# Gathered expert rows in four buffers, and the transposes of the next tile placed ahead of the first layer

### What does this kernel compute?

```python
def _L1_ffn_ref(x, W1, b1, W2, b2, W3, b3, Wg, bg):    # 8 experts, top 2, D = 256, H = 512
    gate_weights = softmax(x @ Wg + bg)
    topv, topi = top_k(gate_weights, 2)
    h = gelu(einsum('bsd,ndh->bnsh', x, W1) + b1)      # layer 1
    h = gelu(einsum('bnsh,nhf->bnsf', h, W2) + b2)     # layer 2
    eo = einsum('bnsf,nfd->bnsd', h, W3) + b3          # layer 3
    comb = sum(one_hot(topi) * topv)                   # only the two chosen experts count
    return einsum('bnsd,bsn->bsd', eo, comb)
```

### Which lines change?

The gathered rows have four buffers in place of two, each with its own semaphore, and the gather for tile i+4 stands ahead of the scatter of tile i-2. In TensorE's program the transposes of tile i+1 move from behind layer 1 of tile i to ahead of it. The loop's step counts in fours instead of twos, and semaphores of a finished phase are used again for six of the expert phase's signals, with their earlier count added. The matmuls, the copies and the sizes of the transfers are the same.

```diff
-        xt = sb("ex_rows", [P, 2, 2 * D], F16)
+        XR = 4
+        xt = sb("ex_rows", [P, XR, 2 * D], F16)
...
-        loaded = [sig("ex_rows_loaded_even"), sig("ex_rows_loaded_odd")]
+        loaded = [sig(f"ex_rows_loaded{n}") for n in range(XR)]
...
-        wready = [sig(f"ex_w{n}_ready") for n in (1, 2, 3)]
-        layer = [sig(f"ex_layer{n}_done") for n in (1, 2, 3)]
+        wready = [sig(f"ex_w{n}_ready", again=True) for n in (1, 2, 3)]
+        layer = [sig(f"ex_layer{n}_done", again=True) for n in (1, 2, 3)]
...
-            for i in range(-2, N + 2):
-                if i + 2 < N:
-                    if i >= 0:
-                        pool.wait_ge(tdone.sem, tdone.at(i + 1))
-                    pool.indirect_dma_start(out=xt[:, i % 2, :], out_offset=None, in_=a["moe_rows"][:, :],
-                                            in_offset=bass.IndirectOffsetOnAxis(ap=m.slot_token[:, i + 2:i + 3], axis=0)
-                                            ).then_inc(loaded[i % 2].sem, 16)
+            for i in range(-XR, N + 2):
+                t = i + XR
+                if t < N:
+                    if t >= XR:
+                        pool.wait_ge(tdone.sem, tdone.at(t - XR + 1))
+                    pool.indirect_dma_start(out=xt[:, t % XR, :], out_offset=None, in_=a["moe_rows"][:, :],
+                                            in_offset=bass.IndirectOffsetOnAxis(ap=m.slot_token[:, t:t + 1], axis=0)
+                                            ).then_inc(loaded[t % XR].sem, 16)
...
-            def transposes(i, par, half):
-
-                o = 1 - par
-                if due((half + 1 + par) * 16):
-                    pe.wait_ge(loaded[o].sem, loaded[o].at((half + 1 + par) * 16))
-                if due(i):
-                    pe.wait_ge(yready.sem, yready.at(i))
-                bank = ps[:, o, :].bitcast(F16)
+            def transposes(t, u, fours):
+
+                pe.wait_ge(loaded[u].sem, loaded[u].at((fours + 1) * 16))
+                if due(t - 1):
+                    pe.wait_ge(yready.sem, yready.at(t - 1))
+                bank = ps[:, u % 2, :].bitcast(F16)
                 for c in range(2 * KD):
-                    last = pe.transpose(bank[:, c * P:(c + 1) * P], xt[:, o, c * P:(c + 1) * P], m.ident16[:])
+                    last = pe.transpose(bank[:, c * P:(c + 1) * P], xt[:, u, c * P:(c + 1) * P], m.ident16[:])
                 last.then_inc(tdone.sem, 1)
...
-            def body(i, par, half, stage):
+            def body(i, u, fours, stage):
+                par = u % 2
+                if stage(1):
+                    transposes(i + 1, (u + 1) % XR, fours + (u + 1) // XR)
                 if stage(0):
                     pe.wait_ge(yready.sem, yready.at(i + 1))
                     pe.wait_ge(wready[0].sem, wready[0].at(i + 1))
                     if due(i - 1):
                         pe.wait_ge(gelu[0].sem, gelu[0].at(i - 1))
                     wide(ps[:, 2 + par, :], views[par][0], yT[:, par], KD, layer[0])
-                if stage(1):
-                    transposes(i, par, half)
...
-            transposes(-1, 1, -1)
+            transposes(0, 0, 0)
             run(pe, body)
```

More of the change, by code:

```diff
@@ L59, with __init__ @@
 class Signal:
-    def __init__(self, sem):
-        self.sem, self.past, self.links = sem, 0, 0
+    def __init__(self, sem, past=0):
+        self.sem, self.past, self.links = sem, past, 0
     def at(self, n):
@@ L289, in quantize_phase @@
         chain.phase_over(chain.links)
+        for name, total in (("q_loaded", 80), ("q_cleared", 3), ("q_summed", 2), ("q_total", 1), ("q_quantized", 2),
+                            ("q_transposed", 4), ("q_copied", 4)):
+            sig.retire(name, total)
 def ffn_phase(nc, m, a, sig, experts=False, begun=False):
@@ L1337, in peeled @@
             def peeled(i):
-                body(i, i % 2, i // 2, lambda o: 0 <= i + o < N)
+                body(i, i % UNROLL, i // UNROLL, lambda o: 0 <= i + o < N)
             for i in range(FIRST):
@@ L1342, in run @@
                 for u in range(UNROLL):
-                    body(j * UNROLL + (FIRST + u), u % 2, j * (UNROLL // 2) + (FIRST + u) // 2, lambda o: True)
+                    body(j * UNROLL + (FIRST + u), u, j + FIRST // UNROLL, lambda o: True)
             for i in range(FIRST + UNROLL * OUTER, N + 2):
@@ L1499, in body @@
                         dve.wait_ge(layer[2].sem, layer[2].at(i - 1))
-                    if not isinstance(half, int) or half > 1:
-                        dve.wait_ge(stored[par].sem, stored[par].at((half - 1) * 16))
+                    earlier = fours * (UNROLL // 2) + u // 2 - 1
+                    if due(earlier):
+                        dve.wait_ge(stored[par].sem, stored[par].at(earlier * 16))
                     v.scalar_tensor_tensor(out=eo[:, par, :], in0=ps[:, 6 + par, 0:D], scalar=1.0 / WS,
@@ L1508, in expert_phase @@
         b3_loaded.phase_over(16 * NE)
+        for n in range(XR):
+            loaded[n].phase_over(16 * ((N + XR - 1 - n) // XR))
         for par in range(2):
-            loaded[par].phase_over(16 * ((N + 1 - par) // 2))
             stored[par].phase_over(16 * ((N + 1 - par) // 2))
@@ L1970, in macaron, with sig, retire @@
         sems = {}
-        def sig(name):
+        spent = []
+        def sig(name, again=False):
             if name not in sems:
-                sems[name] = Signal(ctx.enter_context(nc.semaphore(name)))
+                if again and spent:
+                    sems[name] = Signal(*spent.pop())
+                else:
+                    sems[name] = Signal(ctx.enter_context(nc.semaphore(name)))
             return sems[name]
+        def retire(name, total):
+            spent.append((sems[name].sem, total))
+        sig.retire = retire
         m = Memory()
```

### What did one profiled run look like?

How to read it: one execution, slowest core, us unless ns; L and a number is a source line. 1 busy time by engine, 2 the same in 40 slices (tenths; PEclk the granted TensorE clock), 3 DMA queues, 4 the chain that set the end, 5 groups by cost and what they waited for, 6 DMA issues and landing times. The chain is left out here.

```text
span 1579.7 us, 32733 instructions
## 1 busy us (share of the span) xinstructions
PE 1201.6 (76%) x11892; PEld 831.8 (53%) x11892; DVE 1161.8 (74%) x2338; ACT 671.2 (42%) x1532; POOL 566.8 (36%) x759
## 2 busy tenths in 40 slices
PE   2786659999998765538999993888888328999991
PEld 1453424444443533327988881444444228888881
DVE  7656766777772578777888774999899576788774
ACT  1452115666667365525555551111111124565550
POOL 6313410000000266413444442565657412544440
PEclk9997889999999887859999996999999658999996
DMA  4001840343300144312111113101110011111115
GB/s 148 1 1 40 132 109 10 52 56 47 42 2 1 58 134 137 104 54 65 47 40 45 41 41 117 41 27 37 31 34 14 16 59 47 44 43 43 43 41 170
DMA packets 63555, 87.58 MB, mean 55 GB/s; under 512 B 10658, under 2 KB 43490, under 8 KB 63330
## 3 DMA queue, kind: packets, MB, share of 16 engines
q1 hardware_dynamic: 53794, 63.77, 16.2%
q0 software_dynamic: 7488, 20.46, 4.1%
q10 hardware_dynamic: 2176, 2.10, 0.4%
HBM read 63.29 MB, written 22.81 MB: 55 GB/s over the span
## 5 line engine op out<-in xcount | busy, mean ns | idle before, releaser
L1432 ACT ACTIVATE ex_gelu<-ps,ex_biases 128x128 f32<-128x128 f32 x624 | 178.4, 369 | 202.5 <-PE ps L1389 202.5
L838 DVE TENSOR_REDUCE at_max_pieces<-ps 128x1 f32<-128x512 f32 (+3 forms) x384 | 189.9, 550 | 65.6 <-PE ps L686 50.3
L1389 PE MATMUL ps<-ex_gelu_parts,ex_weights 128*128 128x128 f16 x3744 | 223.2, 220 | 0.0
L820 ACT ACTIVATE expert_weights<-ps 128x512 f32<-128x512 f32 (+3 forms) x384 | 173.1, 491 | 114.1 <-PE ps L699 75.6
L1389 PEld LDWEIGHTS ps<-ex_gelu_parts,ex_weights 128*128 128x128 f16 x3744 | 213.5, 98 | 0.0
L1467 DVE COPY ex_weights<-expert_weights 128x2048 f16 (+1 forms) x234 | 199.8, 881 | 0.7 <-issue 0.7
L1365 POOL DMA_INDIRECT moe_out<-ex_out,slot_outputs x78 | 88.9, 1140 | 238.1 <-DVE ex_out L1502 238.1
L1359 POOL DMA_INDIRECT ex_rows<-moe_rows,slot_tokens x78 | 129.9, 1665 | 96.7 <-POOLq L1054 59.7
L150 POOL TENSOR_TENSOR newton<-rstd 128x4 f32<-128x4 f32 x36 | 10.5, 293 | 385.9 <-DVE rstd L144 383.9
L683 PE MATMUL ps<-expert_weights 96*128 96x512 bf16 (+3 forms) x384 | 117.9, 337 | 23.3 <-DVE at_max_pieces L838 16.0
L1389 PE MATMUL ps<-ex_yT,ex_weights 128*128 128x128 f16 x1872 | 121.2, 223 | 15.9 <-DVE ex_yT L1477 15.5
(11 more groups left out here) (249 smaller groups left out, 2198.6 us busy)
## 6 DMA issues: line engine op xcount, KB each, us to landing
ew_raw<-in_L_ffn_W SPq DMA_DIRECT2D x32, 512.0 KB, 3.7
expert_weights<-qk_parts SPq DMA_DIRECT2D x96, 128.0 KB, 6.8
qk_parts<-pr_parts SPq DMA_DIRECT2D x16, 384.0 KB, 2.5
moe_rows<-rt_rows SPq DMA_DIRECT2D x8, 512.0 KB, 3.0
re_expert_rows<-moe_out SPq DMA_DIRECT2D x16, 256.0 KB, 2.7
re_rotation<-in_c_rotation SPq DMA_DIRECT2D x16, 256.0 KB, 2.6
co_rows<-moe_out SPq DMA_DIRECT2D x16, 256.0 KB, 4.8
w_natural<-in_L_ffn_w SPq DMA_DIRECT2D x2, 1024.0 KB, 7.8
```

What stands on the lines that cost most here:

```text
L820: nc.scalar.activation(E[:, (s * NU + u) % 2, hh, j * P:GW], ps[:, SB + n % NSB, j * P:GW], ACT.Exp, scale=HD ** -0.5).then_inc(ex.sem, 1)
L838: nc.vector.tensor_reduce(mx[:, s % 2, hh * BT + i, bk:bk + 1], ps[:, max_bank(c), 0:width(pieces[n])], AX.X, ALU.max).then_inc(mxd.sem, 1)
L1389: last = pe.matmul(bank[:, mo * P:(mo + 1) * P], w[:, pw, k, mo * P:(mo + 1) * P], act[:, pa, k, :], start=(k == 0 and n == 0), stop=(k == ...
L1432: last = nc.scalar.activation(g32[:, n, c, :], bank[:, c * P:(c + 1) * P], ACT.Gelu, bias=bb[:, par, n, c:c + 1], scale=scale)
```

### How fast was the old version?

| what | value |
|---|---|
| timed runs: median (lowest to highest) | 1577.99 us (1577.02 to 1582.92) |
| profiled execution: span of the core (its own time is not recorded apart from the span) | 1579.7 us |
| mean granted TensorE clock, share of full | 0.900 |
| PE busy over the span | 1201.6 us (76%) |
| DVE busy over the span | 1161.8 us (74%) |
| ACT busy over the span | 671.2 us (42%) |
| POOL busy over the span | 566.8 us (36%) |
| first and last layer-1 matmul of the first expert phase | 715.9 and 942.8 us |
| last layer-1 matmul of the second expert phase | 1535.4 us |

### What was expected?

The prediction took TensorE and VectorE, both nearly full and waiting for each other in turn, to bound the expert phases. It summed 11 + 7 - 2 = 16 us, from 1578 to 1562 us, range 1556 to 1573.

### What happened to the run time?

Run time went down by 0.99%.

| what | before | changed |
|---|---|---|
| timed runs: median (lowest to highest) | 1578.51 us (1577.02 to 1582.92) | 1566.61 us (1558.97 to 1568.08) |
| ratio, 95% interval | | 0.9901 [0.9877, 0.9925] |
| profiled execution: span | 1579.7 us | 1564.3 us (its time 1566.1 us) |
| mean granted TensorE clock | 0.900 | 0.899 |
| first expert phase, first to last yT copy | 715.4 to 940.6: 225.2 us | 714.5 to 932.2: 217.7 us |

A ratio of 0.9901 is 0.99% of 1578.5 us less, or 15.6 us; its interval goes from 11.8 to 19.4 us. The two expert phases are shorter by 7.5 + 7.6 = 15.1 us in the traces, so nearly the whole difference of the spans (15.4 us) lies in them.

What follows compares the result with a forecast made beforehand.

Steps and rivals of the forecast that it cites:

- The gather term: Ahead of the transposes in both expert phases: four buffers remove TensorE's wait for gathered rows, up to 11.7 us, 11 counted.
- The transposes' term: Between yT copy and layer 2: 0.23 us of transposes move into TensorE's wait for yT, at most 14.7 us, 7 counted.
- The cost at the start of a phase: First tile of each expert phase: layer 1 stands behind the second gather, costing 1 to 2 us per phase.
- VectorE as the next limit: Expert phases: VectorE limits next, with only 0.30 x 78 = 23 us of waits for ScalarE to gain.
- ceiling of 26 us: Both expert phases: the most the change could save, up to 11.7 us from the gather and 14.7 us from the transposes.
- The strongest case against: Expert phases: VectorE's copy order sets the step, savings only lengthen the yT wait; about 1580 us; within 0.5% 0.16, slower 0.04.

### Why was the prediction right in its sum and wrong in its parts?

**The sum.** Forecast were 16 us less, 1562 us, from 1556 to 1573 us; the measured ratio of 0.9901 [0.9877, 0.9925] is 15.6 us less than 1578.5 us, and the median was 1566.6 us. Both lie in the range, and the direction was right. The main cause is shown by the parts run alone: the buffers take away TensorE's wait for the gathered rows, 19.9 us over both phases to 0.2 us, and the new order keeps that saving, which otherwise for the most part turns into a longer wait for VectorE's copy of yT (24.4 us in the kernel before, 38 us with the buffers alone, 24.6 us with both). That the sum came so near was luck in part, since its two large terms were wrong in opposite ways.

The 64 steps in the loops, where the granted clock was full in these traces, took 386.4 us before and 375.5 us after, 10.9 us less (375.6 us in a second trace of the changed kernel); with the buffers alone they took 383.3 and 384.6 us in two traces. The other 4.2 us of the 15.1 us lie at the two ends of the phases, and there the clock has a share: in the two phases together TensorE was granted half its clock for 14.6 us in the trace before and for 10.9 us after, which by an estimate (half of the difference) is worth some 1.8 us at most. Over the whole execution the mean grant was 0.900 before and 0.899 after.

**The gather term: mis-sized twice.** The prediction took TensorE's wait for the gathered rows, ahead of the transposes, from the rows of the matmuls, 0.15 us a tile, and counted 11 of 11.7 us as gain. The wait itself was larger: the starts of the weight loads give 19.9 / 78 = 0.26 us a tile, since the modelled ends of the matmuls hide short waits. Its worth by itself was smaller: four buffers with the old order took 0.9975 [0.9961, 0.9988] of the time before, 4 us. Of the 20 us that no longer were spent on the gather, 14 came back ahead of layer 1. In the loop of the second phase all of it came back: 193.5 us before, 194.0 us with the buffers alone. In this kernel, whose two engines wait for each other in turn, a wait taken away was a gain only as far as the next wait on the same engine didn't take it up.

**The transposes' term: too small.** The transposes move into TensorE's wait for yT, ahead of layer 1, and the prediction counted 7 us for that, half of the 14.7 us that this wait came to by the matmul rows. With the gather wait gone that room was 38 us, and the 0.23 us of transposes a tile, 18 us in all, fell into it. Beside each other on one chip, the new order on top of the buffers was worth 0.9975 - 0.99 = 0.75%, or 12 us, and the wait for yT fell by 38.6 - 24.7 = 13.9 us. The two errors, 11 us for 4 and 7 us for 12, have opposite signs and nearly cancel. The step that failed was to price the two parts as a sum: they are not independent. The new order with two buffers was 54 us slower (1.0342), because TensorE then asked for the rows earlier than the gather had them, 1.05 us of waiting a tile, with layer 1 held up behind the transposes.

One reading of a line was wrong as well. The prediction put the low part of the GELU, for which VectorE waited 0.25 us in the step shown of the kernel before, behind that step's layer 2 at 845.85; it began at 844.72, ahead of it, and belongs to the layer 2 of the step before. The chain from layer 2 over ScalarE to VectorE is there, one step further back, and no term of the sum rests on it.

**The cost at the start of a phase: about as said in the first, not readable in the second.** Forecast were 1 to 2 us a phase, since layer 1 of the first tile now stands behind the second gather. It now begins 1.5 to 1.7 us after the first yT copy has begun (before: 0.5 us). In the first phase the first four steps, from yT copy to yT copy, took 21.0 us where they took 19.9 us, a loss of 1.1 us. In the second they took 20.9 us where they took 23.6 us, but there the granted clock stood at half for 4.8 us, before for 11.7 us, so one trace each doesn't show what the later start cost.

**VectorE as the next limit: held.** The prediction named VectorE as the next limit, so that not all of its ceiling of 26 us would come; 15.6 us came, and TensorE still stands idle 24.6 us ahead of layer 1 in the changed kernel. With VectorE's copy of the layer-3 weights cut from 2048 to 64 columns in the loop (which leaves out work that the result needs), the time fell by another 8.8 us, with 2 to 15 us allowed by the intervals, and that wait to 12.5 us. Most of the wait lies in every fourth step, where the loop turns: 6.26 us in the first phase and 6.81 us in the second, the other steps 5.64 us. One turn in the second phase:
```profile
1390.36 0.42 DVE L1509 SCALAR_TENSOR_TENSOR ex_out<-ps,ex_b 128x256 f32<-128x256 f32 x1 [0.27 <-issue]
...
1391.91 0.17 DVE L1470 COPY ex_biases<-expert_b 128x4 f32 x1 [1.13 <-ACT ex_gelu L1436]
...
1395.12 0.41 DVE L1482 COPY ex_yT<-ps 128x512 f16<-128x512 f16 x1
...
1395.77 1.44 PE L1392 MATMUL ps<-ex_yT,ex_weights 128*128 128x128 f16 x23 [1.11 <-DVE ex_yT L1482]
```
From the start of the result's last operation to the first copy of the next step VectorE took 1.55 us here, where the median of all steps is 0.94 us; yT comes late by it, and TensorE waits 1.11 us. The row names ScalarE as the releaser, but the wait in question is for a GELU of a tile earlier, long done; between the two copies VectorE's sequencer worked through the loop's branch and the loading of the next expert's number. At the other turns the same stretch took 1.38 us in the first phase and up to 1.59 us in the second, 0.4 to 0.65 us over the median. The delay grows behind that copy: from the start of the result's operation to the start of the yT copy VectorE took 4.37 us (median) at the first phase's turns and 4.75 us at the second's, against 3.79 us in the other steps, so 0.58 and 0.96 us of the 0.62 and 1.17 us by which these steps are longer. In the first phase that is nearly all. In the second the turn is not the whole cause: with eight steps in the loop the steps in the middle of the body, where no loop turns, still took 6.13 to 6.20 us, and VectorE 4.17 to 4.21 us from result to yT copy. Why is open.

**The strongest case against, that VectorE alone sets the step,** was forecast at 1580 us. It came true for two thirds of the gather wait when the buffers stood alone, and not for the change as a whole, because the transposes left the stretch between layer 1 and layer 2, on which VectorE's next low part, and so its next yT copy, depends: in 216 us of the first phase its wait for ScalarE was 10.7 us before, 11.1 us with the buffers alone, and 6.3 us with both.

### What carries over to other kernels?

Where two engines wait for each other in turn, price a removed wait by the next wait on the same engine, and look for independent work that can stand in that next wait: here the four buffers alone gave 4 us, the new order of the transposes alone cost 54 us, and both together gave 15.6 us. Before work is moved ahead in an engine's order, see that its inputs are there by then; here the deeper buffers were what paid for the move. Read an engine's short waits from the weight loads' rows as well as from the matmuls', and compare steps by their place in the loop, since one step of several can hold most of what is left: here every fourth held over two thirds of the wait for yT that remained.

### What did the runs show of the hardware?

A longer loop body was not free. With eight steps in the loop instead of four, the steps at the second phase's two turns took 11.0 and 10.8 us, and VectorE stood still for 4.81 us at one of them while four packets of instructions were loaded; the first phase's turns, in the same source, had no such stop. The Trainium skill, "Runtime: NRT & Kernel Launch", section "Instruction fetch mechanics", says that a taken branch whose target isn't in the engine's window of two pages of instructions must fetch that page by DMA before it goes on. The trace agrees: 3.75 us from VectorE's branch to its next operation (0.36 us at the same turn of the first phase), with the four instruction packets in the same 10 us, and none at the last six turns of that phase in the four-step kernel; which engine the packets were for, the trace doesn't say.

The stop cost more than itself. TensorE stood idle for 5.3 us behind it, its granted clock fell to half (1.2 of 2.4 GHz) for 6.8 us, and the next step took 8.1 us.
